# Value matmuls of two heads in one burst of eight, every second head step

**Profiler page.** The page is one execution under the profiler, slowest core; times in us unless marked ns, Lnnn a source line. Parts: engine busy times, 40 slices in busy tenths (PEclk is TensorE's granted clock), DMA queues, the critical chain, the costliest instruction groups (busy, mean ns, idle before and its releaser), DMA issues.

```text
span 3760.6 us, 68909 instructions
## 1 busy us (share of the span) xinstructions
PE 3428.2 (91%) x18626; PEld 1308.2 (35%) x18626; DVE 2715.8 (72%) x5047; ACT 2365.8 (63%) x5043; POOL 1283.4 (34%) x1577
## 2 busy tenths in 40 slices
PE   6769999999999999958888867999999999999994
PEld 4423333333333333315555542333333333333331
DVE  4557888888888888816666646788888888888872
ACT  2326677767776777735666643677676766777662
POOL 3143333333333333203434443333333333333324
PEclk9879999999999999976787877999999999999997
DMA  3144444445444544410000014444544455445432
GB/s 112 53 94 116 116 112 108 113 118 114 109 112 119 115 109 111 98 57 1 21 16 21 10 32 101 110 109 112 120 114 109 110 118 117 109 108 120 118 92 64
DMA packets 257400, 349.17 MB, mean 93 GB/s; under 512 B 63594, under 2 KB 208254, under 8 KB 238590
## 3 DMA queue, kind: packets, MB, share of 16 engines
q1 hardware_dynamic: 257278, 347.68, 38.6%
HBM read 222.28 MB, written 89.33 MB: 83 GB/s over the span
## 4 chain that ended last, share of the span: by engine, by line
PE 67%; DMA 10%; POOL 8%; issue 6%; DVE 4%; ACT 3%; SPq 2%; POOLq 0%; DVEq 0%; ACTq 0%
PE bank L884 16%; PE bank L902 16%; PE bank L907 15%; DMA arena<-parts_between 5%; DMA parts_between<-kparts 4%; PE bank L840 2%; PE bank L862 2%; PE bank L932 2%; PE bank L864 2%; PE bank L963 2%; PE bank L853 2%; ACT nodes L1152 2%; PE bank L845 1%; POOL kparts L653 1%; POOL qh L651 1%
## 5 line engine op out<-in xcount | busy, mean ns | idle before, releaser
L1328 DVE TENSOR_REDUCE negm<-bank 128x1 f32<-128x512 f32 x3072 | 1956.3, 682 | 553.6 <-PE bank L902 551.5
L1108 ACT ACTIVATE pt<-bank 128x512 f32<-128x512 f32 x3072 | 1674.7, 596 | 644.2 <-PE bank L907 641.9
L902 PE MATMUL bank<-arena 96*128 96x512 bf16 x3072 | 1188.2, 388 | 71.5 <-DMA arena<-parts_between 66.1
L907 PE MATMUL bank<-arena 99*128 99x512 bf16 x3072 | 1175.8, 384 | 18.6 <-ACT pt L1108 7.3
L884 PE MATMUL bank<-pt,va 128*32 128x512 f32 x6144 | 830.5, 609 | 0.0
L902 PEld LDWEIGHTS bank<-arena 96*128 96x128 bf16 x3072 | 299.4, 98 | 1024.4 <-DVE negm L1328 771.8
L907 PEld LDWEIGHTS bank<-arena 99*128 99x128 bf16 x3072 | 298.6, 98 | 528.2 <-ACT pt L1108 372.7
L635 POOL TENSOR_TENSOR mparts<-negm,unit 128x32 bf16<-128x32 f32 x96 | 23.1, 241 | 1054.8 <-DVE negm L1328 1054.8
L649 POOL TENSOR_TENSOR qparts<-qh,unit 128x512 bf16<-128x512 f32 x96 | 99.9, 1041 | 697.0 <-ACT qh L1117 681.1
L694 POOL TENSOR_TENSOR nodes<-nodes,rcb 128x512 f32<-128x512 f32 x128 | 133.3, 1041 | 336.4 <-DVE rcb L1403 319.0
L1152 ACT ACTIVATE nodes<-nodes,nmb 128x160 f32<-128x160 f32 x512 | 211.5, 416 | 33.3 <-DVE nmb L1395 31.1
(11 more groups left out here) (168 smaller groups left out, 3470.3 us busy)
## 6 DMA issues: line engine op xcount, KB each, us to landing
arena<-parts_between SPq DMA_DIRECT2D x192, 384.0 KB, 4.6
arena<-parts_between SPq DMA_DIRECT2D x192, 256.0 KB, 4.6
parts_between<-qparts SPq DMA_DIRECT2D x96, 384.0 KB, 2.5
parts_between<-kparts SPq DMA_DIRECT2D x96, 384.0 KB, 4.6
xv<-nodes SPq DMA_DIRECT2D x102, 256.0 KB, 2.4
arena<-parts_between SPq DMA_DIRECT2D x192, 128.0 KB, 5.1
rcp_rows<-reciprocals_between SPq DMA_DIRECT2D x768, 32.0 KB, 1.8
wqk<-projections SPq DMA_DIRECT2D x96, 129.0 KB, 4.6
```

The lines of the kernel that those rows point to most:

```text
L902: mm(s_ring[((r * H + h) * C + c) % S_BANKS][:, :], stack_q[r][0:ROWS, h, c * P:(c + 1) * P], stack_k[r][0:ROWS, h, :], start=True, stop=T ...
L907: mm(t_ring[c % T_BANKS][:, :], stack_k[tr_][0:ROWS + PARTS, th, c * P:(c + 1) * P], stack_q[tr_][0:ROWS + PARTS, th, :], start=True, stop ...
L1108: nc.scalar.activation(pt[:, keep(c, tr_, th), :], t_ring[c % T_BANKS][:, :], ACT.Exp, scale=float(DH) ** -0.5).then_inc(exp_done, 1)
L1328: nc.vector.tensor_reduce(out=negm[:, r, c, h:h + 1], in_=s_ring[((r * H + h) * C + c) % S_BANKS][:, :], op=ALU.max, axis=AX.X, negate=Tru ...
```

**Old kernel.**

| what | value |
|---|---|
| time, median of 3 runs | 3759.88 us (3748.8 to 3761.02) |
| profiled execution, its span | 3760.6 us |
| busy PE, DVE, ACT, POOL | 91%, 72%, 63%, 34% |
| PE, DVE, ACT busy in 1000 to 1100 us | 99.2%, 80.6%, 71.0%, granted clock 1.00 |
| reductions L1328 in 500 to 1500 us | 1104, 682 ns each, idle before them 180.4 us |
| exponentials L1108 in 500 to 1500 us | 1104, 596 ns each, idle before them 217.7 us |
| scaling of o_low, L1333, in 500 to 1500 us | 34, 681 ns each |

**Reference program.**

```python
for c in range(6):                      # nodes; inputs are earlier nodes
    q = ew[c, 0] * (nodes[in_q] @ We[eq] + be[eq])
    k = ew[c, 1] * (nodes[in_k] @ We[ek] + be[ek])
    v = ew[c, 2] * (nodes[in_v] @ We[ev] + be[ev])
    nodes[c] = act_w[c] * mha(q, k, v) + q
# mha, 8 heads of 16, S = 512:
    scores = einsum('bqhd,bkhd->bhqk', qh, kh) / sqrt(16)
    ctx = einsum('bhqk,bkhd->bqhd', softmax(scores), vh)
    return ctx @ wo
```

**Modification.** The value matmuls run in odd head steps only: chunks 0 and 1 of two heads, and chunks 2 and 3 of the two heads before them, eight matmuls in four strips, two in each. The rings of `pt` for chunk 0 grow from two heads to three. The output matmuls (`node`) move from the end of head step 5 to the middle of head step 6, and ScalarE evicts them in step 6, ahead of o_high. The semaphore counts follow the new bursts; the maxima matmuls stay after head step 0.

```diff
-T_LAG, PV_LAG = 11, 12
-BURSTS = UNITS * H + C - 1
-PT_RING = (2, 3, 4, 4)
-PT_AT = (0, 2, 5, 9)
+T_LAG, PAIR_LAG = 11, 13
+BURSTS = UNITS * H // 2 + 1
+PT_RING = (3, 3, 4, 4)
+PT_AT = (0, 3, 6, 10)
...
                 def values(v, r, h):
+                    newer, older = back(v, h, PAIR_LAG, r), back(v, h, PAIR_LAG + 2, r)
+                    if live(newer[0]):
+                        U, ph = UNITS * f + newer[0], newer[1]
+                        if ph % QUAD == 0:
+                            at_least(pe, o_out, 2 * U + ph // QUAD - 1)
+                        if ph == 0:
+                            pe.wait_ge(v_out, U + 1)
+                        pe.wait_ge(exp_done, C * (U * H + ph + 1) + 2)
...
+                    for i in range(C // 2):
+                        for (pu, first_head, pr), chunk in ((newer, i), (older, C // 2 + i)):
+                            if not live(pu):
+                                continue
+                            for ph in (first_head, first_head + 1):
+                                last = mm(o_bank[ph // QUAD][ph % QUAD * VW:(ph % QUAD + 1) * VW, :],
+                                          va[:, pr, chunk, ph % QUAD, ph // QUAD * DH:ph // QUAD * DH + VW],
+                                          pt[:, keep(chunk, pr, ph), :], start=(chunk == 0), stop=(chunk == C - 1))
...
-                            if c == 1:
+                            if c == 1 and h % 2:
                                 values(v, r, h)
+                            if c == 1 and h == 6 and live(v - 3):
+                                node(v - 3, r % RING)
...
-                        if h == 5 and live(v - 3):
-                            node(v - 3, r % RING)
...
-                                if c in (0, C - 1) and (not isinstance(v, int) or burst + c // (C - 1) > BURSTS * f):
-                                    act.wait_ge(pv_done, burst + c // (C - 1))
+                                if c == 2 and th % 2 == 0 and (not isinstance(tu, int) or tu * H + th >= 2):
+                                    act.wait_ge(pv_done, BURSTS * f + tu * (H // 2) + th // 2)
...
-                        if h == 6 and live(v - 2):
-
-                            act.wait_ge(pv_done, BURSTS * f + v * H + h - PV_LAG + 1)
-                            nc.scalar.activation(o_high[:, :], o_bank[1][:, :], ACT.Copy).then_inc(o_out, 1)
-                        if h == 5 and live(v - 3):
+                        if h == 6 and live(v - 3):
                             act.wait_ge(nd_full, U - 2)
                             nc.scalar.activation(node_at((4 * ((v - 3) // B) + 8) // 5 % SLOTS * B + (v - 3) % B), misc[:, :], ACT.Identity, bias=we[:, 2 * D:EW]).then_inc(nd_out, 1)
+                        if h == 6 and live(v - 2):
+
+                            act.wait_ge(pv_done, BURSTS * f + (v - 2) * (H // 2) + 5)
+                            nc.scalar.activation(o_high[:, :], o_bank[1][:, :], ACT.Copy).then_inc(o_out, 1)
```

More of the change, by code:

```diff
@@ L866, in values @@
                 def values(v, r, h):
-                    last = None
[L869 to L885, removed]
+                    newer, older = back(v, h, PAIR_LAG, r), back(v, h, PAIR_LAG + 2, r)
@@ new lines, in values @@
+                    if live(newer[0]):
[5 more added lines that the diff above has]
+                        pe.wait_ge(exp_done, C * (U * H + ph + 1) + 2)
+                    elif live(older[0]):
+                        pe.wait_ge(exp_done, C * ((UNITS * f + older[0]) * H + older[1] + 2))
@@ L1095, in ffn, with row_maxima @@
             def ffn(f):
+                def row_maxima(U):
+                    at_least(act, m_in, 16 * PARTS * (U - 1))
+                    act.wait_ge(m_full, U)
+                    nc.scalar.activation(mrow[:, :], misc[0:PARTS * H, :], ACT.Copy).then_inc(m_out, 1)
                 def step(v, r):
@@ L1101, in step @@
                             g = (UNITS * f + tu) * H + th
-                            burst = BURSTS * f + v * H + h - PV_LAG
                             for c in range(C):
-                                if c in (0, C - 1) and (not isinstance(v, int) or burst + c // (C - 1) > BURSTS * f):
-                                    act.wait_ge(pv_done, burst + c // (C - 1))
+                                if c == 2 and th % 2 == 0 and (not isinstance(tu, int) or tu * H + th >= 2):
+                                    act.wait_ge(pv_done, BURSTS * f + tu * (H // 2) + th // 2)
                                 act.wait_ge(t_full, 4 * g + c + 1)
@@ L1110, in step @@
                         if h == 0 and live(v - 1):
-                            at_least(act, m_in, 16 * PARTS * (U - 1))
-                            act.wait_ge(m_full, U)
-                            nc.scalar.activation(mrow[:, :], misc[0:PARTS * H, :], ACT.Copy).then_inc(m_out, 1)
+                            row_maxima(U)
                         if h == 1 and live(v + 1):
@@ L1123, in step @@
                         if h == 2 and live(v - 2):
-                            act.wait_ge(pv_done, BURSTS * f + v * H + h - PV_LAG + 1)
+                            act.wait_ge(pv_done, BURSTS * f + (v - 2) * (H // 2) + 3)
                             nc.scalar.activation(o_low[:, (r - 2) % RING, :], o_bank[0][:, :], ACT.Copy).then_inc(o_out, 1)
-                        if h == 6 and live(v - 2):
-                            act.wait_ge(pv_done, BURSTS * f + v * H + h - PV_LAG + 1)
-                            nc.scalar.activation(o_high[:, :], o_bank[1][:, :], ACT.Copy).then_inc(o_out, 1)
-                        if h == 5 and live(v - 3):
+                        if h == 6 and live(v - 3):
                             act.wait_ge(nd_full, U - 2)
                             nc.scalar.activation(node_at((4 * ((v - 3) // B) + 8) // 5 % SLOTS * B + (v - 3) % B), misc[:, :], ACT.Identity, bias=we[:, 2 * D:EW]).then_inc(nd_out, 1)
+                        if h == 6 and live(v - 2):
+                            act.wait_ge(pv_done, BURSTS * f + (v - 2) * (H // 2) + 5)
+                            nc.scalar.activation(o_high[:, :], o_bank[1][:, :], ACT.Copy).then_inc(o_out, 1)
                 run(act, step)
@@ L1345, in step @@
                             if live(v - 2):
-                                dve.wait_ge(pv_done, BURSTS * f + v * H + (H - 1) - PV_LAG)
+                                dve.wait_ge(pv_done, BURSTS * f + (v - 2) * (H // 2) + 5)
                             elif f:
```

**After the run.** Slower: a run takes 3.5% more time than it did.

| what | before | after |
|---|---|---|
| time, median | 3756.79 us (3748.8 to 3761.02) | 3886.52 us (3881.3 to 3889.12) |
| ratio to before, 95% interval | 1 | 1.0346 (1.0330 to 1.0362) |
| profiled execution, its span | 3760.6 us | 3883.8 us |
| mean granted clock of TensorE | 0.934 | 0.930 |

The change costs 130 us, 1.35 us for each of 96 units. First the head of the page after: no engine has much more to do (PE 3431 us busy against 3428; only the weight loads, PEld, which run beside the matmuls, rise from 1308 to 1348), and the others are idle for longer.

What follows compares the result with a forecast made beforehand. TensorE was taken as busy nearly throughout, with VectorE and ScalarE only a few banks behind. Waits outweighing its 88 us saving made a unit 30.3 to 30.6 us instead of 29.0; taking 120 us extra gave 3880 us, range 3740 to 3950.

Steps and rivals of the forecast that it cites:

- What a burst saves on TensorE: Value bursts: eight matmuls take about 1.86 us; a pair of bursts saves 0.23 us, 88 us over 96 units.
- That ScalarE takes it back in plain steps: Plain head steps: ScalarE's exponentials and two banks make a pair 6.18 us against 6.21, so the saving is gone.
- The stall of 0.4 us behind a projection: Where a projection stands between bursts: four exponentials in a row behind its eviction stall TensorE 0.4 us.
- Steps 3 to 7: VectorE's extra operations in steps 4 to 6 leave TensorE waiting for score banks: 15.5 us instead of 14.4.
- the later output matmuls: In steps 3 to 7: output matmuls, now later, and the next burst starve VectorE again; no separate size given.
- the hand count: Whole unit walked: 30.3 to 30.6 us instead of 29.0, 125 to 155 us over 96 units.
- The way to the other side: Whole kernel: waits hide under each other as now, the 88 us stand, time 3672 us; chance of faster 0.20.
- the 88 us: TensorE time saved by half as many bursts: 0.9 us a unit, over 96 units, if nothing else waited.

**Why the prediction was right in its sum, and where it missed.**

**The main cause.** The change made the kernel slower, 3887 us for 3757 (predicted 3880), because a burst of eight value matmuls holds TensorE for 1.86 us in one piece, longer than the scores that stand in the banks keep VectorE and ScalarE at work. After the burst of head step 3 VectorE had stood idle for 1.54 us, where it was 0.69 after a burst of four, and ScalarE for 1.06, where it was 0.20; TensorE then waited 1.07 us for VectorE to free a bank. That the burst is the cause is shown by splitting it into two of four, with the matmuls paired as in the change and the output matmuls at their old place: 3764.5 us, a ratio of 1.0005. With the output matmuls at their old place too, but the eight in one piece, the kernel took 3912.9 us.

**What a burst saves on TensorE: right.** The prediction put a burst of eight at 1.86 us against twice 1.00, and 0.23 us saved for a pair with the gap ahead of it. The trace after shows 1.86. The Trainium skill (TensorE: Matmul & The Clock Gate, Part 3, The mechanism) says that small matmuls at different positions of the array overlap. The trace agrees, with matmul instructions of 613 ns on average of which the sixteen of a burst take 1.92 us.

**That ScalarE takes it back in plain steps: right.** It was to be 6.18 us for a plain pair of steps, no gain on 6.21. With VectorE's reductions cut to half length, so that its queue drops out, the stretch between the bursts of steps 3 and 5 took 6.12, and TensorE's waits in it were for ScalarE. The stall of 0.4 us behind a projection comes out at 0.36, if it is read as what exponentials of half length give back between the bursts of steps 1 and 3 (7.66 to 7.30).

**Steps 3 to 7, 15.5 us where there were 14.4: right in the sum.** They took 15.42 in the median (7.32 from the burst of step 3 to that of step 5, and 8.10 on to step 7). But the shares differ from the way it was argued: the loss is all in the first part (6.20 before), and the second, where the next burst was to starve VectorE again, took 8.18 before. VectorE's three operations on o_low and o_high were taken at 0.68, 1.46 and 0.68 us, as in the trace before; after the change the first took 1.43 and the second 0.68, since GpSimd's splitting of the keys now began before the first and not after it. The scores wait directly behind that one: TensorE stood still for 1.07 us before the burst of step 5. How much of the loss comes from this meeting with GpSimd is open: no run moved the scaling alone.

**That the later output matmuls add to the loss: wrong.** The prediction counted them among what starves VectorE. VectorE does wait longer behind them (1.69 us in the median, against 1.28 with them at their old place), but put back they cost 26 us more (3912.9 against 3886.5), so moving them was the part of the change that helped; most of it by fewer bursts at half clock, 8 units of 82 against 19.

**What was left out: the clock.** The prediction has no term for it. In about one unit of nine TensorE, having stood still for a microsecond, went through a burst at half clock, 2.8 to 3.6 us for 1.92. Taken as the difference of mean and median between steps 3 and 7, that is an estimated 0.15 us a unit over both stages, or 14 us in all (0.24 in the stretch from 500 to 1540 us, which holds more of these bursts). Without it the waits make some 1.1 us a unit, less than the hand count of 1.3 to 1.6 (30.3 to 30.6 us where there were 29.0). The count overstated the stalls outside steps 3 to 7: it had 0.2 to 0.5 us there, and measured are 0.06, 0.24 lost between steps 1 and 3 and 0.18 won between 7 and 1. The prediction took 120 us for its count of 125 to 155, which is 1.25 a unit; the clock filled the gap from 1.1. That the sum came out within 7 us owes something to that, and so to luck. The clock reads as a consequence of the stall and not as a rival to it: with either consumer made faster, these bursts are all but gone.

**The way to the other side, 3672 us, was not open.** It took the 88 us of saved TensorE time as there for the taking if no wait ate them. With reductions and exponentials of half length the kernel before took 3763.6 us, no faster than whole (ratio 1.0009), though its plain steps fell from 3.10 to 2.85 us: TensorE then waits at the head of each unit for the loads of the stacked queries and keys, 42 us in 1000 against 3.6. The changed kernel with the same halving took 3746.0. So with consumers at half length the change wins 18 us, and not 88. Those loads take a part of the rest (24 us in 1000), and the scaling of o_low another: 1.28 us beside GpSimd, with TensorE waiting 0.52 us behind it in each unit.

**What to carry to other kernels.**

On an engine that feeds others through a few banks, the longest piece of work that is not for them can count as much as the sum: compare the piece (1.86 us here) with what the banks ahead hold (two exponentials of 0.545 us make 1.09; three reductions of 0.63 make 1.89, but only if all three banks are full, and VectorE's 1.54 us of idle time says that they were not), and expect a merged burst to be paid back wherever that is less. A busy share of 99% with waits of 0.2 us in every step says that two limits lie close together; look for a third, the chain of loads, before counting saved time as won. A hand walk of the queues through the one stage where an extra consumer operation stands is worth more than a sum over the unit.

**What the runs showed of the hardware.**

Two-input operations of VectorE on SBUF took 0.68 us where none of GpSimd's was under way at their start or it was just ending, 1.43 to 1.56 where one had begun 0.14 to 0.25 us before, and 0.86 to 1.28 where one was further on. Of such a pair the one that began first kept its time. Before the change the scaling of o_low began 0.11 us ahead and took 0.68, and GpSimd's split took 1.47 where 1.04 is usual; after it the split began 0.16 us ahead and took 1.04, and the scaling 1.43, while GpSimd's next operation, begun within the scaling, went from 1.16 to 1.48. The reductions, which read PSUM, stayed at 679 ns on average (682 before). The Trainium skill (SBUF — State Buffer, Who interferes with whom) says that an instruction of VectorE with two SBUF inputs contends with one of GpSimd that reads SBUF. The trace agrees. Which operation is hit was decided by a shift of a few tenths of a microsecond elsewhere; where exponentials of half length let the scaling begin first again, the stretch around it was 0.76 us shorter, though no run moved the scaling alone.

TensorE was granted 1.00 of its clock up to the wait, and 0.50 within a burst in which it was busy all of the time, after a stretch of 2 us in which it had been busy for 0.92; in most units the same wait of 1.07 us left the clock alone. The Trainium skill (TensorE: Matmul & The Clock Gate, What's actually happening) calls the throttled state the default, which activity releases. The trace agrees as far as low activity came first. Why one unit of nine and not all is open; no run was made on it.
